# A selective scan whose products by B are made with time on the partitions, and whose products by C move to GpSimd

## What was changed

The product du*B is made with time on the partitions. du (a tile of 512 steps by 256 channels) and B are turned by TensorE, and copied to SBUF by VectorE, once for each half of a sequence and once for each stage. Then B of one state is a scalar per partition. A unit has four blocks of 128 steps by 256 channels: ScalarE scales three of them, VectorE (`share`) the fourth, and eight transposes of TensorE turn the products back into PSUM, where the scan reads them. The decays go to SBUF instead of PSUM. The scan is two instructions, one for each half of the channels; its first value in the second half of the time is the kept last state, so that the carried product and the small addition go. GpSimd multiplies the states by C. The C rows are stored to DRAM once a stage and come back for each unit as a row broadcast over 128 partitions, in a ring of four. The split of B and C into three bf16 parts goes.

```diff
@@ -168,10 +165,11 @@
 
         tok = sb("tok", [P, 4, L])
         dBu = sb("dBu", [P, 4, L])
-        acoef = [sb(f"acoef{x}", [P, HF, N]) for x in pair]
-        carry = sb("carry", [P, HF, N])
+        BT = sb("BT", [P, 2, TB, N])
+        last = sb("last", [P, HF, N])
 
         lg, lg2, eq, comb = ([sb(f"{n}{x}", [P, TB, E]) for x in pair] for n in ("lg", "lg2", "eq", "comb"))
+        rows = [nc.dram_tensor(f"C_rows{x}", [N, L], F32).ap() for x in pair]
         pick = [[sb(f"pick{k}{x}", [P, TB, E]) for k in range(2)] for x in pair]
         top = [[sb(f"top{k}{x}", [P, TB]) for k in range(2)] for x in pair]
         first = [[sb(f"first{k}{x}", [P, TB]) for k in range(2)] for x in pair]
@@ -184,6 +182,8 @@
             sp = [for_layers.enter_context(nc.sbuf_tensor(f"sp{x}", [P, HF, L], F32)) for x in pair]
             hs = for_layers.enter_context(nc.sbuf_tensor("hs", [P, 4, L], F32))
         du = sp
+        duT = [[sp[x][:, :, c * BANK:(c + 1) * BANK].rearrange("p f (b d) -> p f b d", d=HF * P) for c in range(NC)] for x in pair]
+        BLOCKS = BANK // P
 
         w_parts = sb("w_parts", [P, 3, 2, EX * H], F32R)
         xhi, xlo = ([sb(f"{n}{x}", [P, L], F32R) for x in pair] for n in ("xhi", "xlo"))
@@ -191,7 +191,7 @@
 
         u, gate, delta = ([work[:, (2 * a + x) * HF * L:(2 * a + x + 1) * HF * L].rearrange("p (f t) -> p f t", t=L) for x in pair]
                           for a in range(3))
-        Bn = work[:, 6 * HF * L:6 * HF * L + DEEP * BANK].rearrange("p (k t) -> p k t", t=BANK)
+        Cn = work[:, 6 * HF * L:6 * HF * L + DEEP * BANK].rearrange("p (k t) -> p k t", t=BANK)
 
         zz = work[:, 4 * HF * L:4 * HF * L + L + 2 * PAD]
 
@@ -315,7 +317,12 @@
             if U >= 0:
                 engine.wait_ge(signal, U + 1)
 
-        hC = tok[:, 2:2 + RING, :]
+        hC = hs[:, RING:2 * RING, :]
+        dA = tok[:, 2:2 + RING, :]
+
+        def duT_number(p, l, q):
+
+            return (p * NL + l) * 2 * NC + q
 
         def batch(t, p, x_):
 
@@ -351,7 +358,24 @@
                 sp_.dma_start(xtok[:, x_, :, :], batch(x, 0, x_)).then_inc(x_in[x_], 16)
             for dst, src in loads[LAYERS:]:
                 sp_.dma_start(dst, src).then_inc(experts_loaded, 16)
+            def C_rows(p):
+
+                for l in layers:
+                    for x_ in (1, 0):
+                        sp_.wait_ge(act_done, at(act_of, p, f"xd{l}{x_}"))
+                        if (p, l) != (0, 0):
+                            sp_.wait_ge(hC_ready, unit_number(p, l, 0))
+                        sp_.dma_start(rows[x_], xd[x_][R + N:R + BC, :]).then_inc(C_kept, 16)
+                    for k, (x_, c, n) in enumerate(SCAN):
+                        U = unit_number(p, l, k)
+                        if k == 0:
+                            sp_.wait_ge(C_kept, 16 * 2 * (p * NL + l + 1))
+                        after(sp_, hC_ready, U - DEEP)
+                        sp_.dma_start(Cn[:, k % DEEP, :], rows[x_][n:n + 1, c * BANK:(c + 1) * BANK].partition_broadcast(P)
+                                      ).then_inc(C_landed[k % DEEP], 16)
+
             for p in range(0, NB // 2 - 1):
+                C_rows(p)
 
                 sp_.wait_ge(dve_done, at(dve_of, p, f"h{NL - 1}1"))
                 for x_ in pair:
@@ -395,27 +420,14 @@
                     pool.wait_ge(dve_done, at(dve_of, p, f"du1{l}0"))
                     for k, (x_, c, n) in enumerate(SCAN):
                         U = unit_number(p, l, k)
-                        after(pool, h_ready, U - DEEP)
-                        if k >= DEEP and SCAN[k - DEEP][1] == 0:
-
-                            m = SCAN[k - DEEP][2]
-                            owner = SCAN[k - DEEP][0]
-                            pool.wait_ge(acoef_made, (scan_number(p, l, owner) + 1) * HF)
-                            nc.gpsimd.tensor_tensor(carry[:, :, m:m + 1], slot(hs, k - DEEP, STATES)[:, :, BANK - 1:BANK], acoef[owner][:, :, m:m + 1],
-                                                    ALU.mult).then_inc(carried, 1)
-                        after(pool, B_copied, U)
-                        if (x_, c, n) == (1, 0, 0):
-                            pool.wait_ge(du1_ready, (p * NL + l + 1) * HF)
-                        product = nc.gpsimd.tensor_tensor(slot(dBu, k, DEEP), halves(du[x_], c),
-                                                          Bn[:, k % DEEP, :].unsqueeze(1).broadcast_to([P, HF, BANK]), ALU.mult)
+                        pool.wait_ge(h_ready, HF * (U + 1))
                         if c == 0:
-                            product.then_inc(dBu_ready, 1)
-                        else:
-                            product.then_inc(dBu_made, 1)
-                            pool.wait_ge(dBu_made, carry_number(p, l, k))
-                            pool.wait_ge(carried, carry_number(p, l, k))
-                            nc.gpsimd.tensor_tensor(slot(dBu, k, DEEP)[:, :, 0:1], slot(dBu, k, DEEP)[:, :, 0:1], carry[:, :, n:n + 1],
@@ -516,37 +528,35 @@
                         act.wait_ge(act_done, at(act_of, p, f"exp{f}{l}{x_}"))
                         act.activation(sp[x_][:, f, :], sp[x_][:, f, :], ACT.Ln, bias=one[:, 0:1]).then_inc(act_done, 1)
 
-                    def decay_across(x_):
-
+                    def products(k):
+                        U = unit_number(p, l, k)
+                        x_, c, n = SCAN[k]
+                        if n == 0:
+                            act.wait_ge(duT_kept, duT_number(p, l, k // N) + 1)
+                            act.wait_ge(B_kept, p * NL + l + 1)
+
+                        after(act, dBu_ready, U - DEEP)
+                        for b in range(BLOCKS - 1):
+                            act.activation(dBu[:, k % DEEP, b * HF * P:(b + 1) * HF * P], duT[x_][c][:, b // 2, b % 2, :], ACT.Copy,
+                                           scale=BT[:, x_, c * BLOCKS + b, n:n + 1]).then_inc(product_made, 1)
+
+                    def decays(k):
+                        U = unit_number(p, l, k)
+                        x_, c, n = SCAN[k]
+                        if U >= RING:
+                            act.wait_ge(h_ready, HF * (U - RING + 1))
+                        if (c, n) == (0, 0) and x_ == 1:
+                            act.wait_ge(delta1_ready, (p * NL + l + 1) * HF)
                         for f in range(HF):
-                            if x_ == 0:
-                                act.wait_ge(dve_done, at(dve_of, p, f"delta{f}{l}0"))
-                            else:
-                                act.wait_ge(delta1_ready, (p * NL + l) * HF + f + 1)
-                            act.activation(acoef[x_][:, f, :], A_s[:, l, f, :], ACT.Exp,
-                                           scale=delta[x_][:, f, BANK:BANK + 1]).then_inc(acoef_made, 1)
-
-                    def copy_B(k):
-                        U = unit_number(p, l, k)
-                        after(act, B_spread, U)
-
-                        after(act, dBu_ready, U - DEEP)
-                        act.activation(Bn[:, k % DEEP, :], ps[:, 0, :], ACT.Copy).then_inc(B_copied, 1)
+                            act.activation(slot(dA, k)[:, f, :], delta[x_][:, f, c * BANK:(c + 1) * BANK], ACT.Exp,
+                                           scale=A_s[:, l, f, n:n + 1]).then_inc(dA_ready, 1)
 
                     def scan():
-                        for k in range(AHEAD):
-                            copy_B(k)
-                        for k, (x_, c, n) in enumerate(SCAN):
-                            U = unit_number(p, l, k)
-                            if (c, n) == (0, 0):
-                                decay_across(x_)
-                            if k + AHEAD < len(SCAN):
-                                copy_B(k + AHEAD)
-
-                            after(act, h_ready, U - RING)
-                            for f in range(HF):
-                                act.activation(ps[:, 4 + HF * (k % RING) + f, 1:BANK], delta[x_][:, f, c * BANK + 1:(c + 1) * BANK], ACT.Exp,
-                                               scale=A_s[:, l, f, n:n + 1]).then_inc(dA_ready, 1)
+                        products(0)
+                        for k in range(len(SCAN)):
+                            decays(k)
+                            if k + 1 < len(SCAN):
+                                products(k + 1)
 
                     second_half(0)
                     first_half(1)
@@ -683,20 +693,48 @@
                                                        start=(f == 0), stop=(f == HF - 1))
                         ins.then_inc(pe_done, 1)
 
-                def spread(k, kind, bank, ready):
-
-                    x_, c, n = SCAN[k]
-                    nc.tensor.matmul(ps[:, bank, :], sel[:, kind + n:kind + n + 1].broadcast_to([3 * BC, P]),
-                                     bcs[x_][:, c * BANK:(c + 1) * BANK], start=True, stop=True).then_inc(ready, 1)
-
-                FRONT = AHEAD + 4
-
-                def spread_B(k):
```

(192 more changed lines are left out.)

## The computation

```python
x_dbl = xs @ Wx.T
dlt, B, C = jnp.split(x_dbl, [dt_rank, dt_rank + n], axis=-1)
delta = jax.nn.softplus(dlt @ Wdt.T + bdt)
A = -jnp.exp(A_log)
# selective_scan, for every time step t of each sequence:
dA = jnp.exp(d_t[..., None] * A)
h = dA * h + (d_t * u_t)[..., None] * B_t[:, None, :]
y = jnp.einsum('bdn,bn->bd', h, C_t)          # then + u * D
```

## Where the time went without the edit

| | |
|---|---|
| median of the timed runs | 1607.48 us |
| profiled execution / its span | 1604.35 us / 1602.5 us |
| mean granted clock of TensorE | 0.955 of full speed |
| busy: VectorE (DVE) | 1325.3 us, 83% |
| busy: TensorE (PE) / its weight loads (PEld) | 1220.2 us, 76% / 610.0 us, 38% |
| busy: GpSimd (POOL) | 929.2 us, 58% |
| busy: ScalarE (ACT) | 842.0 us, 53% |

### Its profile

The page is one execution under the profiler, slowest core; times in us unless marked ns, Lnnn a source line. Parts: engine busy times, 40 slices in busy tenths (PEclk is TensorE's granted clock), DMA queues, the critical chain, the costliest instruction groups (busy, mean ns, idle before and its releaser), DMA issues.

```text
span 1602.5 us, 12186 instructions
## 1 busy us (share of the span) xinstructions
PE 1220.2 (76%) x3648; PEld 610.0 (38%) x3648; DVE 1325.3 (83%) x1119; ACT 842.0 (53%) x1288; POOL 929.2 (58%) x700
## 2 busy tenths in 40 slices
PE   5667677785777776999985777678667777779997
PEld 3222222232222224777631222223222222257775
DVE  4899999779999985866557999996799999668563
ACT  3655555365555536555466555553655555455555
POOL 1287777118777735656505877760387777266663
PEclk9889999997999997999997999999889999979999
DMA  5000000000000000000000000000000000000000
GB/s 145 0 0 0 1 0 1 0 0 0 1 0 1 1 0 27 1 1 1 1 27 0 0 0 1 0 1 0 0 1 0 0 1 0 0 1 1 0 1 27
DMA packets 14869, 9.68 MB, mean 6 GB/s; under 512 B 2034, under 2 KB 14291, under 8 KB 14803
## 3 DMA queue, kind: packets, MB, share of 16 engines
q1 hardware_dynamic: 14802, 8.91, 2.0%
HBM read 6.81 MB, written 2.10 MB: 6 GB/s over the span
## 4 chain that ended last, share of the span: by engine, by line
PE 39%; DVE 32%; issue 22%; ACT 4%; DVEq 1%; POOL 1%; SPq 0%; DMA 0%; POOLq 0%; ACTq 0%
DVE tok L1009 18%; PE ps L827 17%; PE ps L689 6%; DVE hs L1000 6%; PE ps L734 3%; PE ps L771 2%; PE ps L749 2%; PE ps L682 2%; PE ps L704 2%; ACT dBu L454 1%; ACT dBu L452 1%; PE ps L668 1%; DVE work L979 1%; DVE work L1016 1%; PE ps L758 1%
## 5 line engine op out<-in xcount | busy, mean ns | idle before, releaser
L409 POOL TENSOR_TENSOR dBu<-sp,work 128x1024 f32<-128x1024 f32 x256 | 602.4, 2355 | 109.0 <-DVE hs L1000 88.1
L1000 DVE TENSOR_TENSOR_SCAN hs<-ps,dBu 128x1024 f32<-128x1024 f32 x256 | 586.5, 2293 | 15.0 <-ACT ps L548 14.5
L720 PE MATMUL ps<-tok,ident 128*128 128x512 f32 x1024 | 486.9, 599 | 0.0
L689 PE MATMUL ps<-bcs,sel 96*128 96x512 bf16 x512 | 201.2, 396 | 301.1 <-DVE tok L1009 235.4
L534 ACT ACTIVATE work<-ps 128x512 f32<-128x512 f32 x256 | 153.0, 598 | 397.1 <-PE ps L689 396.5
L548 ACT ACTIVATE ps<-work,A_s 128x511 f32<-128x511 f32 x512 | 331.6, 684 | 23.3 <-DVE hs L1000 23.2
L1009 DVE TENSOR_TENSOR tok<-hs,ps 128x1024 f32<-128x1024 f32 x256 | 308.7, 1206 | 2.2 <-PE ps L689 2.2
L422 POOL TENSOR_TENSOR glo<-dBu,ghi 128x512 fp32r<-128x512 f32 x144 | 190.6, 1324 | 142.1 <-ACT ghi L597 142.1
L689 PEld LDWEIGHTS ps<-bcs,sel 96*128 96x128 bf16 x512 | 49.7, 98 | 544.7 <-DVE tok L1009 405.7
L720 PEld LDWEIGHTS ps<-tok,ident 128*128 128x128 f32 x1024 | 199.3, 195 | 138.3 <-issue 129.2
L827 PE MATMUL ps<-xhi,w_parts 128*128 128x512 f32 x576 | 194.6, 420 | 2.9 <-ACT dBu L605 2.2
(11 more groups left out here) (146 smaller groups left out, 1187.8 us busy)
## 6 DMA issues: line engine op xcount, KB each, us to landing
tok<-in_L_attn_x SPq DMA_DIRECT2D x4, 512.0 KB, 5.2
w_s<-in_L_ffn_w SPq DMA_DIRECT2D x2, 1024.0 KB, 9.0
out<-tok SPq DMA_DIRECT2D x4, 512.0 KB, 3.2
dBu<-in_L_attn_in_proj_w SPq DMA_DIRECT2D x1, 512.0 KB
w_s<-in_L_ffn_sw SPq DMA_DIRECT2D x3, 128.0 KB, 4.3
dBu<-in_L_attn_out_proj_w SPq DMA_DIRECT2D x1, 256.0 KB
dBu<-in_L_attn_x_proj_w SPq DMA_DIRECT2D x1, 192.0 KB
dBu<-in_L_attn_dt_proj_w SPq DMA_DIRECT2D x1, 128.0 KB
```

What stands on the lines that cost most here:

```text
L409: product = nc.gpsimd.tensor_tensor(slot(dBu, k, DEEP), halves(du[x_], c), Bn[:, k % DEEP, :].unsqueeze(1).broadcast_to([P, HF, BANK]), AL ...
L689: nc.tensor.matmul(ps[:, bank, :], sel[:, kind + n:kind + n + 1].broadcast_to([3 * BC, P]), bcs[x_][:, c * BANK:(c + 1) * BANK], start=Tru ...
L720: ins = nc.tensor.matmul(ps[:, 2 + f, :], ident[:, :], slot(hC, k)[:, f, :], start=False, stop=n == N - 1)
L1000: nc.vector.tensor_tensor_scan(hs[:, k % STATES, :], banks(4 + HF * (k % RING), HF), dBu[:, k % DEEP, :], 0.0, ALU.mult, ALU.add).then_inc ...
```

## Forecast, written ahead of the run

VectorE was taken to bound the old scan units at 3.31 us, GpSimd's chain the new at 2.9 us. Sum: 1607 - 105 (units) + 20 (copies of turned du) = 1522 us, range 1455 to 1600.

## Timing with the edit

Run time went down by 8.2%.

The changed kernel takes 1475.78 us (median of 4, 1472.93 to 1476.08), the kernel before 1607.87 us in the same comparison: ratio 0.9179, 95% interval 0.9161 to 0.9196, about 132 us less. The profiled execution took 1472.93 us, its span is 1471.1 us, and TensorE's mean granted clock is 0.958 (before 0.955).

What follows compares the result with a forecast made beforehand.

Steps and rivals of the forecast that it cites:

- The direction and the main cause: Scan stages: VectorE bounds at 3.31 us a unit; GpSimd takes its product by C; faster by over 0.3%, chance 0.84.
- The size of a unit: Scan stages: a unit falls from 3.31 to 2.9 us, saving 0.4 us x 256 = 105 us.
- GpSimd's chain of 2.45 + 0.3 + 0.15 us: Each unit: product by C with small copy 2.45, rest during VectorE's tensor_scalar 0.3, handing over about 0.15; 2.9 us.
- the tensor_scalar sitting out a product: Each unit: tensor_scalar waits out a whole GpSimd product, about 5.0 us a unit, some 2040 us; slower, chance 0.13.
- What bounds the unit: Scan units: GpSimd's own chain, with rest during the tensor_scalar and handing over, 2.9 us a unit.
- the four engines close to one another: Per unit: VectorE 2.65 us, GpSimd 2.45, ScalarE 2.5, TensorE 2.7 to 3.0.
- Its 2.65 us for VectorE: Per unit on VectorE: two half-width scans, about 2.35 us together, and a 256-wide tensor_scalar, estimated 0.3 us.
- Its 2.7 to 3.0 us for TensorE: Per unit on TensorE: four passes into y (1.88 us) and eight transposes (1.09 us).
- What comes back in each quarter: VectorE's sixteen copies of the turned du, 1.2 us each, cost 20 us in all.
- The start of a stage and the C rows: Before each scan stage: about 5 us freed by dropped splits, used up again; C rows, asked four units ahead, hidden.

## Looking back

### Why the time fell by 132 us, and why the prediction's range held it

- **The direction and the main cause: right.** The prediction put the gain down to the product by C leaving VectorE, which was busy without a gap at 3.31 us a unit (a unit is one sequence, one half of the time and one state; there are 256). In the changed kernel the unit is 2.61 us. With the product put back on VectorE and all else as changed, the unit was 3.92 us and the kernel took 1759.64 us (one run), 284 us more than the 1475.78 us of the changed one, and more than before. That move is the whole gain. The new way of making du*B costs VectorE time by itself: 0.24 us of tensor_scalar a unit, and 2.37 us for the scan in two instructions where one took 2.20 from start to start; the product by C itself took 1.31 us in that run and 1.11 before. It pays only since it leaves GpSimd free to take the product by C.
- **The size of a unit: wrong, 2.61 us and not 2.9.** The step that failed is GpSimd's chain of 2.45 + 0.3 + 0.15 us, with the tensor_scalar of VectorE as time in which GpSimd rests. The two do exclude each other elsewhere, but in the steady units nothing is lost by it. GpSimd's product and the tensor_scalar both follow the end of a scan, and so start 0.2 us apart (163.95 and 163.79 us), at the seam between two products of GpSimd. The median of the tensor_scalar is 329 ns, and it was 329 ns on average in the run in which GpSimd had no product at all. GpSimd's products start 2.60 us apart (161.35, 163.95), each 2.4 us long. What was a rival of the prediction, the tensor_scalar sitting out a product, happens 12 times in all, once after each inner quarter boundary (a quarter is 16 units: one sequence and one half of the time): the mean of 392 ns against 329 is 16 us over 256 units, where the rival asked for 2.4 us in each.
- **What bounds the unit: forecast as GpSimd, measured as TensorE, with VectorE level with it in half of the units.** TensorE needs 1.73 + 0.87 us. VectorE needs 2.37 + 0.24 us in the second half of the time, where the scan starts from the kept state, and 2.25 + 0.24 in the first, where it starts from zero. With four of the eight transposes left out the unit stayed at 2.61 us in the second half and fell from 2.59 to 2.52 in the first. With VectorE's block of du*B cut to 4 columns (0.12 us less) it stayed at 2.59. With both it fell to 2.50 in the second half, VectorE's own need by then, and the kernel took 1438.32 us. The prediction had the four engines close to one another, and they are (11.00, 11.00, 10.65 and 10.09 us busy of 11.00 for TensorE, VectorE, ScalarE and GpSimd between 164 and 175 us). Its 2.65 us for VectorE was near. Its 2.7 to 3.0 us for TensorE was too long, as it added durations (1.88 and 1.09 us) of pipelined operations that follow each other 0.15 and 0.22 us earlier.
- **What comes back in each quarter: mis-sized.** 20 us were forecast, the 16 copies of the turned du alone; TensorE's work at a boundary was put at nothing. The units give 256 x 0.70 = 179 us, the kernel is 132 us faster, so some 47 us came back. A quarter takes 46.3 us from gate to gate; 16 units of 2.61 are 41.8, so 4.5 us are something else. Before it was 54.24 - 16 x 3.31 = 1.3 us, VectorE's gate alone, since TensorE had slack to hide its part. Now both are full. Without the turns and copies of du, which lie inside the quarters, in three of four quarters the kernel took 1453.82 us (22 us less), and without the matmuls that start y with u*D, at the boundaries and in the kernel before as well, 1461.05 us (15 us less). Without those matmuls the 12 long waits of the tensor_scalar were gone too. What makes up the rest of the 47 us was not tested.
- **The two errors were of opposite sign**: 0.29 us x 256 = 74 us too little gain from the units, about 27 us too little loss in the quarters. The forecast of 1522 us is 46 us above the measured time, inside the range of 1455 to 1600. That it came so near is luck: with the right unit and the 20 us as forecast the sum would have been 1607 - 179 + 20 = 1448 us, below the range.
- **The start of a stage and the C rows: right in sum.** The first scan starts at 86.88 us against 87.14. The forecast was that what the dropped splits of B and C free (about 5 us) is used up by the turn, copy, products and turn ahead of the first scan; the two came out even, but neither was measured by itself. The rows of C (256 KB a unit, 3.1 us to land) are not on the chain.

The page "SBUF — State Buffer" of the Trainium skill, sections "SBUF: two separate sides" and "Who interferes with whom", says that VectorE and GpSimd share one pair of ports as an exclusive lock, held for a whole instruction, and that a VectorE instruction takes it in a two-port mode or, against a GpSimd operation that reads SBUF, with two SBUF inputs. The trace agrees on both sides: the scan, with its dA in SBUF and du*B in PSUM, ran 2.45 us beside a full product of GpSimd, the same as in the run without GpSimd's product (2.45 us), while the tensor_scalar from SBUF to SBUF started at 142.06 us into a product that ran 141.11 to 143.48, and ended at 143.62. The prediction had read the same from the kernel before, where an add of GpSimd took 3.27 us on average beside VectorE's 2-byte copies; in the changed kernel, where these copies are gone, it took 2.35.

### What to carry to other kernels

When one engine is full and another does a product of the same cost for it, ask which of the two products can be given a third home; here 284 us hung on that swap, though the new home cost TensorE and ScalarE more work, and VectorE a part of what it had saved. Work it out by start-to-start distances and not by durations, for every engine that comes near the bound, and price the periodic work (the multiplication of y by its gate, the first matmuls into an accumulator, turned copies) anew: what sat in an engine's slack before is paid in full once that engine is full. Where VectorE and GpSimd exclude each other, look at when the short instruction starts: here it cost nothing between two products of GpSimd, and up to 1.45 us more when a late product was already running. A difference of medians can hide that two kinds of units are held by different engines, so take them apart by kind.

### What the runs showed of the hardware

- Eight transposes of 128x128 float32 cost TensorE 0.87 us, 0.11 us each, although each has its own weight load; the granted clock of a stretch full of them stayed at 1.00, the 2.4 GHz level.
- A VectorE tensor_scalar of 4 columns took 0.20 us where one of 256 took 0.33. Making it 64 times narrower saved 0.12 us.
- Two scans of 512 columns cost 2.33 us with a constant as the first value and 2.45 us with the first value from SBUF, against 2.29 us for one of 1024 columns in the kernel before.
- ScalarE's 256-wide copies with a scale per partition follow each other in 0.40 us (one alone is 0.49 us, three in a row are 1.29). The page "VectorE: DVE Perf Modes" of the Trainium skill, section "The TRN2 errata — SBUF-src ops pay a fixed extra latency per instruction", gives ScalarE 224 cycles and one per column at 1.2 GHz from SBUF to SBUF; by that, as an estimate from the page, a copy would be 0.40 us. The trace agrees with it for the distance from start to start; the record of one alone is longer.
